# Values of the first ring blocks kept on chip, the order of the sum matmuls in odd blocks, and the last rows of the pairwise layer added into x

### Which function is being tuned?

```python
h = jnp.maximum(_layernorm(x), 0.0); x = x + _L0_gnn_ref(h, adj, L0_gnn_a)
h = jnp.maximum(_layernorm(x), 0.0); x = x + _L1_gnn_ref(L1_gnn_t, h, adj, L1_gnn_W1, ...)   # l1a, l1b
h = jnp.maximum(_layernorm(x), 0.0); x = x + _L2_gnn_ref(h, positions, curv_feats, adj, ...)  # pairwise
h = jnp.maximum(_layernorm(x), 0.0); x = x + _L3_gnn_ref(h, adj, L3_gnn_weight, ...)

# one four-head attention (l1a, l1b)
h = jnp.einsum('nf,hfd->hnd', x, W)
e = jax.nn.leaky_relu(f1[:, :, None] + f2[:, None, :], ALPHA)
att = jax.nn.softmax(jnp.where(adj[None] > 0, e, NEG), axis=-1)
out = jax.nn.elu(jnp.einsum('hnm,hmd->hnd', att, h))
```

### What was edited?

It has three parts. In `gat` the ring of values becomes a tensor that lives through both phases; in `prepare` ScalarE copies the first ring's blocks (four, eight in l0) from `hs` into it, amid the copies of the row factors, and `attend` loads only later blocks. In l1a and l1b, in odd blocks of the groups t = 2 and 3, the sum matmuls are issued before the contraction of the heads instead of behind it; the group t = 1 is written out of the loop. In l2 the last tile's result is added into x itself; its write to DRAM falls away, and the reload of x leaves those rows out and waits for one write fewer.

```diff
@@ prepare, scalar
+            def first_values():
+
+                act.wait_ge(s_scaled, 2)
+                act.copy(layer["values"][:], hs[:, 0:layer["ring"], 0:CX])
+
...
                         act.copy(target[:, 0, h, c * BANK:(c + 1) * BANK], ps[:, n % RINGS, :]).then_inc(s_be, 1)
+                        if target is rowf and not pair and h * BW + c == min(4, nh * BW) - 1:
+                            first_values()
@@ attend, sync
-                sp.dma_start(aux[:, k % RING, :],
-                             layer["aux"][bass.ds(j, 1), :, :].rearrange("a p c -> (a p) c")
-                             ).then_inc(s_val[k % RING], 16)
+                    sp.dma_start(aux[:, k % RING, :],
+                                 layer["aux"][bass.ds(j, 1), :, :].rearrange("a p c -> (a p) c")
+                                 ).then_inc(s_val[k % RING], 16)
@@ attend, tensor, contract
-                pe.wait_ge(s_val[k % RING], (it * (NB // RING) + t * (UN // RING) + k // RING + 1) * 16)
+                if not (isinstance(it, int) and isinstance(t, int) and it == 0 and t * UN + k < RING):
+                    pe.wait_ge(s_val[k % RING], (it * (NB // RING) + t * (UN // RING) + k // RING) * 16)
...
+                def head_sums():
+
+                    bank_free(5)
+                    return sum_weights([a[:, F + h:F + h + 1].broadcast_to([P, 32]) for h in range(nh)],
+                                       [w[:, (k * nh + h) % 8, :] for h in range(nh)], start)
+                sums_first = elu and k % 2 == 1 and not isinstance(t, int)
                 if nh > 1:
+                    if sums_first:
+                        pe.wait_ge(s_w, first_w + n + nh)
+                        head_sums()
                     for pair in range(nh // 2):
...
-                    bank_free(5)
-                    ins = sum_weights([a[:, F + h:F + h + 1].broadcast_to([P, 32]) for h in range(nh)],
-                                      [w[:, (k * nh + h) % 8, :] for h in range(nh)], start)
+                    if not sums_first:
+                        ins = head_sums()
@@ attend, tensor, loop
-                with pe.Fori(1, NT) as t:
+                if elu:
+                    for k in range(UN):
+                        contract(it, 1, k)
+                with pe.Fori(2 if elu else 1, NT) as t:
@@ attend_pairwise, sync
                 if q == 2:
-                    sp.wait_ge(s_xo, 16 * NIT2)
-                sp.dma_start(x[:, q * NB // 4:(q + 1) * NB // 4, :], x_rows[:, q * NB // 4:(q + 1) * NB // 4, :]
-                             ).then_inc(pair["x_back"][q], 16)
+                    sp.wait_ge(s_pv, NIT2 * NB + AR)
+                    sp.wait_ge(s_ws, NIT2 * NB + 2)
+                    sp.wait_ge(s_xo, 16 * (NIT2 - 1))
+                part = slice(q * NB // 4, min((q + 1) * NB // 4, NB - IB2))
+                sp.dma_start(x[:, part, :], x_rows[:, part, :]).then_inc(pair["x_back"][q], 16)
@@ attend_pairwise, gpsimd
-            for it in range(NIT2):
+            for it in range(NIT2 - 1):
@@ attend_pairwise, vector, add_means
-                    ins = dve.tensor_tensor(xr[:, b], xr[:, b], att, ALU.add)
+                    rows = xr[:, b] if it + 1 < NIT2 else x[:, NB - IB2 + 2 * r:NB - IB2 + 2 * r + 2, :]
+                    ins = dve.tensor_tensor(rows, xr[:, b], att, ALU.add)
@@ gat
+                layer["values"] = own("values", [P, layer["ring"], F + nh])
```

More of the change, by code:

```diff
@@ L557, in sb @@
             return ctx.enter_context(nc.sbuf_tensor(f"{name}_att_{what}", shape, dt))
-        rowf, adj, raw = layer["rowf"], layer["adj"], layer.get("raw")
+        rowf, adj, raw, aux = layer["rowf"], layer["adj"], layer.get("raw"), layer["values"]
         ot = sb("ot", [P, 6, BANK])
@@ L564, in attend @@
         arows = sb("arows", [P, N], I32)
-        aux = sb("aux", [P, RING, CX])
         w = sb("w", [P, 8, IT])
@@ L939, in contract @@
                                 h = 2 * pair + e
-                                pe.matmul(ps[64 * e:64 * e + 64, 2 * pair + c, :], a[:, 64 * h:64 * h + 64],
+                                ins = pe.matmul(ps[64 * e:64 * e + 64, 2 * pair + c, :], a[:, 64 * h:64 * h + 64],
                                           w[:, (k * nh + h) % 8, c * BANK:(c + 1) * BANK],
                                           start=start, stop=False, skip_group_check=True)
-                    bank_free(5)
-                    ins = sum_weights([a[:, F + h:F + h + 1].broadcast_to([P, 32]) for h in range(nh)],
-                                      [w[:, (k * nh + h) % 8, :] for h in range(nh)], start)
+                    if not sums_first:
+                        ins = head_sums()
                 else:
```

### Where does the old version spend its time?

One profiled execution on the slowest core, in us unless ns is written; L12 is line 12 of the kernel. 1 busy time (PEld: TensorE's weight loads), 2 busy tenths in 40 slices (PEclk: granted clock), 3 DMA queues, 4 the chain that ended last, 5 costly groups with the idle time before them and its releaser, 6 DMA issues. The chain is left out here.

```text
span 5826.6 us, 106394 instructions
## 1 busy us (share of the span) xinstructions
PE 5525.3 (95%) x38643; PEld 3193.9 (55%) x38643; DVE 5157.1 (89%) x5866; ACT 3392.1 (58%) x5952; POOL 25.9 (0%) x50
## 2 busy tenths in 40 slices
PE   7999899998999996999999999999999997899998
PEld 4444422224222325888888888888888886222222
DVE  6767888887998885999999999999999996899998
ACT  1000211112011115998989898989989893788886
POOL 0000000000000000000000000000000000000000
PEclk9999999999999997999999999999999998999999
DMA  5554456653666555545454444445454441443433
GB/s 161 187 184 133 167 208 244 215 202 130 236 219 214 186 200 100 73 54 73 55 73 53 70 60 66 61 57 72 54 75 53 59 57 57 144 129 105 130 102 102
DMA packets 400136, 701.91 MB, mean 120 GB/s; under 512 B 35553, under 2 KB 311361, under 8 KB 391617
## 3 DMA queue, kind: packets, MB, share of 16 engines
q1 hardware_dynamic: 386474, 600.45, 44.0%
q0 software_dynamic: 5760, 71.31, 3.2%
q10 hardware_dynamic: 7680, 27.15, 1.3%
HBM read 597.24 MB, written 101.55 MB: 120 GB/s over the span
## 5 line engine op out<-in xcount | busy, mean ns | idle before, releaser
L1384 PE MATMUL ps<-pair_coef,l_att_diff 121*128 121x128 f32 x16384 | 1920.9, 278 | 41.2 <-DMA l_att_diff<-krow 29.7
L1384 PEld LDWEIGHTS ps<-pair_coef,l_att_diff 121*128 121x128 f32 x16384 | 1871.5, 193 | 145.0 <-ACT x L1195 80.3
L1278 DVE SCALAR_TENSOR_TENSOR x<-pair_rowf,j_part,x 128x512 f32<-128x512 f32 x2048 | 1379.1, 745 | 66.3 <-ACT x L1195 65.9
L1185 ACT ACTIVATE l_att_diff<-pair_cj,j_part 96x256 f32 (+1 forms) x3328 | 1432.9, 502 | 0.0
L1195 ACT ACTIVATE x<-ps 128x1024 f32<-128x1024 f32 x1024 | 1037.3, 1013 | 261.4 <-PE ps L1384 261.3
L1288 DVE TENSOR_TENSOR l_att_wsum<-l_att_wsum,x 128x3072 f32<-128x3072 f32 x248 | 830.8, 3350 | 0.0
L739 DVE SCALAR_TENSOR_TENSOR l1a_att_w<-l1a_own_rowf,j_part,l1a_own_adj 128x1024 f32<-128x1024 f32 x512 | 622.5, 1280 | 90.9 <-PE ps L917 76.0
L739 DVE SCALAR_TENSOR_TENSOR l1b_att_w<-l1b_own_rowf,j_part,l1b_own_adj 128x1024 f32<-128x1024 f32 x512 | 622.3, 1280 | 78.5 <-PE ps L917 65.6
L739 DVE SCALAR_TENSOR_TENSOR l_att_w<-l_own_rowf,j_part,l_att_edges 128x1024 f32<-128x1024 f32 x512 | 623.7, 1280 | 16.7 <-DVE l_att_edges L732 11.9
L635 ACT ACTIVATE l_att_edges<-l_own_raw,j_part 128x1024 int8<-128x1024 f32 x512 | 547.6, 1149 | 93.7 <-DVE l_att_w L739 93.3
L940 PE MATMUL ps<-l_att_w,l_att_aux 128*64 128x512 f32 x2048 | 503.2, 617 | 80.3 <-DVE l_att_w L739 77.1
(11 more groups left out here) (292 smaller groups left out, 3863.4 us busy)
## 6 DMA issues: line engine op xcount, KB each, us to landing
l_own_adj<-adj_t_dram SPq DMA_DIRECT2D x256, 512.0 KB, 3.9
l1a_own_adj<-adj_t_dram SPq DMA_DIRECT2D x128, 512.0 KB, 4.1
l1b_own_adj<-adj_t_dram SPq DMA_DIRECT2D x128, 512.0 KB, 4.1
l_att_diff<-less SPq DMA_DIRECT2D x128, 512.0 KB
l1a_att_arows<-adj_dram SPq DMA_DIRECT2D x16, 2048.0 KB, 9.4
less<-l1a_att_arows POOLq DMA_DIRECT2D x16, 2048.0 KB, 8.1
l1b_att_arows<-adj_dram SPq DMA_DIRECT2D x16, 2048.0 KB, 9.6
less<-l1b_att_arows POOLq DMA_DIRECT2D x16, 2048.0 KB, 8.1
```

The lines of the kernel that those rows point to most:

```text
L1185: ins = act.activation(diff[0:KD, e, g, :], columns, ACT.Relu, bias=ci[:, col:col + 1])
L1278: dve.scalar_tensor_tensor(rows, rowf[:, it % 2, h, :], knee[:, bass.ds(t * TJ + k, 1), h], rows, ALU.max, ALU.mult).then_inc(s_w, 1)
L1384: ins = pe.matmul(ps[:, 2 * (c % 2) + g // 4, col:col + P], diff[0:KM, e, c * CG + g, (k % 2) * P:(k % 2 + 1) * P], coef[:, it % 2, c * CG ...
```

### How long did it take before?

| what | value |
|---|---|
| median of 3 runs | 5830.34 us (5826.79 to 5832.52) |
| profiled execution, its own time | 5828.24 us |
| its span | 5826.6 us |
| PE busy (matmul) | 5525.3 us, 95% |
| DVE busy | 5157.1 us, 89% |
| ACT busy | 3392.1 us, 58% |
| POOL busy | 25.9 us |
| mean granted TensorE clock | 0.98 |

### Faster or slower?

Change in run time: -0.69%.

| | before | after |
|---|---|---|
| median | 5830.98 us (5826.79 to 5832.52, 4 runs) | 5789.48 us (5786.68 to 5795.09, 4 runs) |
| ratio | | 0.9931, 95% interval 0.9914 to 0.9948 |
| span of the profiled execution | 5826.6 us | 5785.0 us |

The kernel is 41.5 us faster, 0.69%. The forecast was 27 us.

The account below looks back on a forecast made before the run. The prediction took TensorE to set the pace in l1a and l1b, and VectorE to be the slower engine in l0. Order 15, values 6 and last rows 6 summed to 27 us, giving 5803 us, range 5791 to 5819.

Parts of the forecast that it names:

- the order of the sums: l1a and l1b, odd blocks: two shape changes per two blocks instead of four, 0.23 us on 64 blocks, 15 us.
- the last rows of l2: Edge from l2 to l3: the dropped write saves about 3.4 us, the earlier reload of x 3 us, together 6 us.
- The feared wait: l1a and l1b: odd blocks need all four heads' weights at their start, cutting 0.31 us at best to 0.23 us.
- The strongest way to a slower kernel: Wait for all four heads costs 0.5 us on 64 blocks, 32 us, ending near 5850 us; chance of slower 0.03.
- The values in l0: Start of l0: TensorE's 13.2 us wait shrinks by about 8, but slower VectorE gains only about 3 us.
- The values in l1a and l1b: Start of l1a and l1b: TensorE no longer waits for values loaded late, about 2 us gained in each.
- The copy: ScalarE's copy of the values, mostly hidden among row-factor copies paced by TensorE, costs about 1 us in sum.

Follow-up runs that it names:

- second comparison: The unchanged kernel after run again beside the kernel before (5826.92 us, 9 runs) on one chip: 5789.99 us, 36.9 us less, ratio 0.9936.

### Why was the prediction wrong, and where it was right?

**The main cause.** The change takes 41.5 us off (36.9 in a second comparison), and no single part carries that. The largest is the order of the sums: with it two blocks of l1a and l1b take 10.59 us instead of 10.87, because two of four changes of matmul shape are left out. That is 18 us over the 64 pairs; alone the part took 13.7 us off. The second is the values kept on chip, most of it in l0, where TensorE sets the pace and starts 7 to 8 us earlier: alone 11.5 us, and with it alone undone the kernel lost 12.1 us. The third is the last rows of l2 added into x: alone 5.9 us, 7.8 us by the waits in the trace.

**The order of the sums: right in mechanism and nearly in size.** The forecast took 0.16 us for each change of shape and 0.23 us saved per odd block, 15 us in all. The pitch shows 0.28, which over 64 blocks is 18 us; the order alone measured 13.7 us (interval 9 to 20). In the eight profiled kernels, the stretch of l1a or l1b from block 16 on took 626.6 to 627.8 us with two changes per two blocks and 634.8 to 637.6 us with four, 9.0 us less in each layer. In front of block 16 the same kernels were 1.4 us slower in the mean, most of them with one stretch of 3.4 us at the half clock behind a wait of TensorE; so about 15 us of the 18 were left, and whether this loss is chance is not settled. With the four changes of shape restored inside the new order, two blocks took 10.88 us again, and the kernel measured 5806.79 us against 5789.99 us for the whole change, 16.8 us apart (two comparisons, with the kernel before at 5827.15 and 5826.92 us). "Mode switching requires drain", says the Trainium skill ("TensorEngine Tiling (Array Packing)", section Key Properties); these runs agree in so far as each change has a price, about 0.15 us between weights of 64 and of 32 columns.

**The feared wait did not come.** The forecast held 0.08 us per odd block back, because an odd block now needs the weights of all four heads at its start, and these might come late. Nothing of that shows: with the wait kept and the four changes of shape restored, two blocks took 10.88 us, as before. The strongest way to a slower kernel, 0.5 us lost in each odd block by this wait, did not appear anywhere.

**The values in l0: the step that failed.** The forecast said that TensorE's wait for the values at the start of l0 shrinks by about 8 us, that "VectorE with two 1.28 us passes a block is the slower engine there", and that l0 therefore gains only 3 us. The first is right, the second wrong. From 100 to 300 us TensorE is busy 199.11 us of 200 and VectorE 148. The forecast gave no time for TensorE. Four matmuls at the 0.43 us that lies between weight loads would be 1.7 us a block, under VectorE's 2.56; but the four matmuls of a block are eight instructions. The profile page before the change has 1024 of them for 128 blocks, busy 444.6 us, and in the steady stretch a block takes 3.43 us. When the slower engine starts earlier, its start counts in full: with the values alone on chip, the first contraction came 8.2 us earlier and l0 was 8.2 us shorter. The waits of VectorE for adjacency tiles, 26.1 us in l0 before, which the forecast took as what could be gained, are how an engine that is ahead waits for the one that frees its tiles. Put 7.3 in place of 3 and the forecast is 31 us.

**The values in l1a and l1b: right at the start of the phase.** TensorE starts 2.5 us behind VectorE's first weights, instead of 4.8 in l1a and 5.3 in l1b. That is 2.2 and 2.8 us gained, where the forecast had about 2 each. How much of it reaches the end is less clear: with the values alone, the profiled l1a and l1b were 1.1 and 0.9 us shorter, within the scatter of such layers (l1a took 800.76 and 805.09 us in two executions of the same kernel). From VectorE's first weights to block 16, eight stretches with the values on chip took 2.5 us less in the mean than eight without, but their ranges overlap (93.2 to 96.3 and 96.1 to 99.6 us). The copy cost nothing that can be seen in l0, where the forecast had 1 us for all layers: with the values alone VectorE begins l0's weights at 82.37 us, against 82.39 before. (In the profiled execution of the whole change it begins at 83.25, but there TensorE delivered the row factors 1.4 us late, before any copy.)

**The last rows of l2: right in mechanism.** The forecast had 3.4 us for the write that falls away and 3 us for the earlier reload of x, together 6. The traces show 4.8 us less idle time at the edge between l2 and l3, so the first term was 1.4 us too small, and 3.0 us less wait for the weights of l3. Alone, the part measured 5.9 us (interval 2 to 13), which does not part 6 from 7.8.

**The range.** It ended at 5791 us, 1.5 us above the measured median. The failed term of l0 makes up 4 us of what is missing. Most of the rest is small terms that were all sized low: 3 us in the order of the sums, 1 us at the start of l1a and l1b, 1 us for a copy whose cost does not show, 1 to 2 us in the last rows. With the sizes that the traces show the sum is 18.2 + 7.3 + 5.0 + 7.8 = 38 us, between the 36.9 and the 41.5 measured; the loss in front of block 16 would take 2.9 us off it. What the first comparison shows above that is in part chance of the clock in its two profiled executions: the `prepare` phase of l1a was 1.6 us shorter after the change, in a stretch that the change does not touch and that took 1.3 us more in the next profile of the same kernel, and the end of l1a ran at a granted clock of 0.96 instead of 0.86, another 1.3 us. Such stretches fall either way (one of the spans after the change was 6.3 us longer than the other), and a range for a sum of small terms has to hold them.

### What carries over to other kernels?

Before a term is sized, look up which engine is busy without a break in that very stretch, with a window of 100 us or more: one line of it (199 of 200 us) would have corrected the l0 term. Count the instructions of a block by the profile page's count divided by the number of blocks, not by the calls in the source. Where two kinds of matmul of different column width alternate, turn every second block's order round so that equal kinds meet; first check that the inputs which are then needed earlier are there.

### What did the runs show of the hardware?

- A change of matmul shape between 128x64 and 128x32 weights cost 0.15 us in a stream that is otherwise gapless (10.87 or 10.88 us with four changes per two blocks, 10.59 with two). The idle time ahead of a weight load is no measure of this price: it was 0.84 us ahead of the 64 column loads behind a change and 0.81 ahead of the 32 column ones, against 0.28 to 0.30 inside a block's run, but also 0.60 to 0.73 where the sums of two blocks meet with no change between them.
- The same kernel's `prepare` phase of l1a took 65.7 us in one execution and 67.0 in another, with the granted clock at 1.00 or 0.91 in one 20 us stretch around a wait of TensorE of 3.3 us.
- With this kernel's fp32 operands, one matmul of the source is two matmul instructions in the profile: l0 has 1024 for 128 blocks of four. With 128 x 128 weights and 512 columns a block takes 3.43 us at a granted clock of 1.00.
